# A recommendation tower on one core: each contracted group passes through an SBUF copy on ScalarE before VectorE multiplies it

**Profiler page.** How to read it: one execution, slowest core, us unless ns; L and a number is a source line. 1 busy time by engine, 2 the same in 40 slices (tenths; PEclk the granted TensorE clock), 3 DMA queues, 4 the chain that set the end, 5 groups by cost and what they waited for, 6 DMA issues and landing times.

```text
span 240.9 us, 7188 instructions
## 1 busy us (share of the span) xinstructions
PE 221.8 (92%) x3316; PEld 82.1 (34%) x3317; DVE 171.1 (71%) x183; ACT 16.2 (7%) x25; POOL 107.5 (45%) x117
## 2 busy tenths in 40 slices
PE   8159999399999999999999999999999999999894
PEld 3025433133333333333332333333333333334340
DVE  0197458529888898989899898899889899950201
ACT  2023010000000000000000000000000000000210
POOL 4777777777777777777777770000000000000000
PEclk9959999979999999999999999999999999999999
DMA  3994211892323324141423143030200000000000
GB/s 93 276 256 146 70 27 31 251 305 55 112 42 102 83 63 110 33 117 30 114 35 106 35 113 87 8 90 3 90 3 3 3 0 3 3 3 0 0 0 0
DMA packets 9113, 17.48 MB, mean 73 GB/s; under 512 B 3335, under 2 KB 3335, under 8 KB 9084
## 3 DMA queue, kind: packets, MB, share of 16 engines
q1 hardware_dynamic: 5500, 13.35, 18.0%
q0 software_dynamic: 3584, 3.68, 8.5%
HBM read 17.02 MB, written 0.00 MB: 71 GB/s over the span
## 4 chain that ended last, share of the span: by engine, by line
PE 77%; POOL 13%; issue 5%; DMA 3%; DVE 2%; ACT 0%; SPq 0%; DVEq 0%
PE t_ps L399 42%; PE z_ps L416 22%; POOL emb L244 13%; PE t_ps L448 6%; PE t_ps L456 3%; PE t_ps L384 3%; DMA emb<-tbl,ids_sb 2%; DMA ids_sb<-ids 1%; PE z_ps L461 1%; DVE prod L326 1%; DVE z_sb L316 1%; DVE prod L343 0%; DVE prod L340 0%; ACT y_sb L279 0%; SPq L197 0%
## 5 line engine op out<-in xcount | busy, mean ns | idle before, releaser
L326 DVE TENSOR_TENSOR prod<-t_ps,feat 128x1024 f32<-128x1024 f32 x128 | 151.7, 1220 | 33.2 <-PE t_ps L399 32.4
L399 PE MATMUL t_ps<-feat,k_sb 64*32 64x512 f32 x2048 | 126.5, 594 | 0.0
L244 POOL DMA_INDIRECT emb<-tbl,ids_sb x112 | 107.0, 956 | 35.5 <-issue 33.8
L416 PE MATMUL z_ps<-prod,ones_at 64*32 64x512 f32 x1024 | 68.4, 591 | 1.4 <-DVE z_sb L316 0.9
L399 PEld LDWEIGHTS t_ps<-feat,k_sb 64*32 64x32 f32 x2048 | 37.3, 107 | 67.0 <-issue 65.3
L416 PEld LDWEIGHTS z_ps<-prod,ones_at 64*32 64x32 f32 x1024 | 19.5, 108 | 38.2 <-issue 26.8
L254 ACT ACTIVATE feat<-t_ps 128x512 f32<-128x512 f32 x15 | 9.0, 598 | 155.0 <-PE t_ps L384 154.8
L448 PE MATMUL t_ps<-z_sb,w_sb 128*128 128x512 f32 x32 | 14.0, 595 | 0.0
L384 PE MATMUL t_ps<-ident,emb 128*128 128x128 f32 x56 | 9.6, 297 | 4.2 <-DMA emb<-tbl,ids_sb 4.2
L368 PE MATMUL t_ps<-prod 125*64 125x512 bf16 x20 | 4.7, 447 | 8.2 <-DVE prod L309 8.2
L384 PEld LDWEIGHTS t_ps<-ident,emb 128*128 128x128 f32 x56 | 6.2, 146 | 15.2 <-issue 9.2
(11 more groups left out here) (30 smaller groups left out, 42.0 us busy)
## 6 DMA issues: line engine op xcount, KB each, us to landing
k_sb<-k_tiles SPq DMA_DIRECT2D x16, 512.0 KB, 3.8
emb<-tbl,ids_sb POOLq DMA_INDIRECT x112, 3.2
w_sb<-ids_up SPq DMA_DIRECT2D x2, 512.0 KB, 14.0
z_sb<-dense_z SPq DMA_DIRECT2D x4, 256.0 KB, 5.7
w_sb<-w SPq DMA_DIRECT2D x4, 256.0 KB
prod<-tbl SPq DMA_DIRECT2D x2, 312.5 KB
w_sb<-w SPq DMA_DIRECT2D x1, 512.0 KB
z_sb<-tbl SPq DMA_DIRECT2D x1, 312.5 KB
```

Of the source, the lines that this page charges most:

```text
L244: pool.indirect_dma_start(emb[:, n, t, EMBED * i:EMBED * (i + 1)], None, tables[f], bass.IndirectOffsetOnAxis(ap=ids_sb[:, t, f:f + 1], ax ...
L326: nc.vector.tensor_tensor(prod[:, g % P_SLOTS, :, :], t_ps[:, FILL["group", g] % T_SLOTS, :, :], row_fields, ALU.mult).then_inc(p_made, 1)
L399: last = nc.tensor.matmul(t_ps[a:a + 32, FILL["group", g] % T_SLOTS, side, :], k_sb[at, g, a:a + 32], feat[at, col, :], start=True, stop=T ...
L416: last = nc.tensor.matmul(z_ps[a:a + 32, i, :], ones_at[half, 31 - at:63 - at], prod[half, g % P_SLOTS, side, :], start=(at == 0), stop=(a ...
```

**Old kernel.**

| what | value |
|---|---|
| median of three runs (lowest, highest) | 243.64 us (242.74, 244.13) |
| the profiled execution's own time | 242.7 us |
| its span | 240.9 us |
| TensorE busy | 221.8 us, 92% |
| VectorE busy | 171.1 us, 71% |
| ScalarE busy | 16.2 us, 7% |
| GpSimd busy | 107.5 us, 45% |
| mean granted TensorE clock | 0.979 of full speed |
| product (line 326), 128x1024 from PSUM and SBUF | 128 times, mean 1220 ns |
| subtraction from SBUF alone (line 296, on z_sb) | 512 columns 0.7 us (693 ns), 640 columns 852 ns |
| TensorE waits from 40 us to 222 us | gathered rows 4.2 us, z_sb 0.9 us, product 0.5 us |

**Reference program.**

```python
e = jnp.stack([tbl_f[ids[:, f]] for f in range(32)], axis=1)      # [512, 32, 64]
p = e[:, ROW_IDX]                                                 # [512, 496, 64]
q = e[:, COL_IDX]
z = jnp.einsum('bne,hne,bnh->bn', p, kernel, q)                   # [512, 496]
h = jnp.concatenate([z, dense_ctx], axis=1)                       # [512, 512]
h = jnp.maximum(h @ W_top1 + b_top1, 0.0)                         # 512 wide
h = jnp.maximum(h @ W_top2 + b_top2, 0.0)                         # 256 wide
y = h @ W_top3                                                    # [512, 1]
```

**Change tried.** ScalarE copies every contracted group from its slot in PSUM to one of eight slots in SBUF (`t_sb`), and VectorE multiplies from there. A PSUM slot is free again when that copy is done. The copies of the fields keep their place among the copies of the groups. K is held in a ring of four chunks in place of all sixteen; what its loads wait for is as before. A batch of sums follows five groups behind and not three; the addition of the first round to z_sb moves with it, from ahead of product 68 to ahead of product 70.

```diff
--- before.py
+++ after.py
@@ -55,9 +55,9 @@
 PARTS = 3
 
 
-K_SEMS, T_SLOTS, P_SLOTS = 4, 3, 8
+K_SEMS, T_SLOTS, S_SLOTS, P_SLOTS = 4, 3, 8, 8
 K_LEAD = 3
-SUM_LAG = 3
+SUM_LAG = 5
 F_LEAD = 2
 
 
@@ -120,7 +120,8 @@
         zeros = sb("zeros", [P, BATCH], BF16)
         ones_at = sb("ones_at", [P, 63])
         feat = sb("feat", [P, NK, BATCH])
-        k_sb = sb("k_sb", [P, NG, P])
+        k_sb = sb("k_sb", [P, K_SEMS * CHUNK, P])
+        t_sb = sb("t_sb", [P, S_SLOTS, 2, BATCH])
         prod = sb("prod", [P, P_SLOTS, 2, BATCH])
         z_sb = sb("z_sb", [P, NZ, BATCH])
 
@@ -163,6 +164,7 @@
         f_copied = sem("f_copied")
         k_loaded = [sem(f"k_loaded{i}") for i in range(K_SEMS)]
         t_made = sem("t_made")
+        t_stored = sem("t_stored")
         p_made = sem("p_made")
         summed = sem("summed")
         z_made = sem("z_made")
@@ -187,7 +189,7 @@
         def slot_free(eng, fill):
             if fill >= T_SLOTS:
                 what, n = FILLS[fill - T_SLOTS]
-                eng.wait_ge(p_made if what == "group" else f_copied, n + 1)
+                eng.wait_ge(t_stored if what == "group" else f_copied, n + 1)
 
         block = ctx.enter_context(nc.Block())
 
@@ -209,7 +211,8 @@
             def load_k(q):
                 if q >= K_LEAD:
                     sp.wait_ge(t_made, CHUNK * (q - K_LEAD))
-                sp.dma_start(k_sb[:, CHUNK * q:CHUNK * (q + 1), :], k_tiles[q]).then_inc(k_loaded[q % K_SEMS], 16)
+                at = CHUNK * (q % K_SEMS)
+                sp.dma_start(k_sb[:, at:at + CHUNK, :], k_tiles[q]).then_inc(k_loaded[q % K_SEMS], 16)
 
             def load_weights():
                 sp.wait_ge(ids_short_made, len(rows))
@@ -265,8 +268,20 @@
 
             for k in LOOKED_UP:
                 shorten_ids(k)
-            for k in range(NK):
+            def store(g):
+                act.wait_ge(t_made, g + 1)
+                if g >= S_SLOTS:
+                    act.wait_ge(p_made, g - S_SLOTS + 1)
+                nc.scalar.activation(t_sb[:, g % S_SLOTS, :, :], t_ps[:, FILL["group", g] % T_SLOTS, :, :],
+                                     ACT.Copy).then_inc(t_stored, 1)
+
+            for k in range(LOOKED_UP[1] + 1):
                 copy_fields(k)
+            for what, n in FILLS[2:]:
+                if what == "group":
+                    store(n)
+                else:
+                    copy_fields(n)
             act.wait_ge(w_loaded, 16 * W_DMAS)
             for m in range(0, M1, 2):
                 act.wait_ge(h1_summed, m + 1)
@@ -318,12 +333,12 @@
 
 
             def multiply(g):
-                dve.wait_ge(t_made, g + 1)
+                dve.wait_ge(t_stored, g + 1)
                 if g >= P_SLOTS:
                     dve.wait_ge(summed, (g - P_SLOTS) // BATCH_G + 1)
                 k, j = GROUPS[g]
                 row_fields = feat[:, j:j + 1, :].broadcast_to([P, 2, BATCH]) if j < k else feat[:, k - 1:k + 1, :]
-                nc.vector.tensor_tensor(prod[:, g % P_SLOTS, :, :], t_ps[:, FILL["group", g] % T_SLOTS, :, :], row_fields,
+                nc.vector.tensor_tensor(prod[:, g % P_SLOTS, :, :], t_sb[:, g % S_SLOTS, :, :], row_fields,
                                         ALU.mult).then_inc(p_made, 1)
 
             for k in LOOKED_UP:
@@ -397,7 +412,7 @@
                     at = slice(64 * side, 64 * side + 64)
                     for a in range(0, P, 32):
                         last = nc.tensor.matmul(t_ps[a:a + 32, FILL["group", g] % T_SLOTS, side, :],
-                                                k_sb[at, g, a:a + 32], feat[at, col, :],
+                                                k_sb[at, g % (K_SEMS * CHUNK), a:a + 32], feat[at, col, :],
                                                 start=True, stop=True, tile_position=(64 * side, a))
                 last.then_inc(t_made, 1)
 
```

**Outcome.** Slower: a run takes 3.3% more time than it did.

| | before | after |
|---|---|---|
| median (lowest, highest) | 243.19 us (242.39, 244.13), 4 runs | 251.34 us (250.01, 252.29), 4 runs |
| ratio to before, 95% interval | | 1.033 [1.026, 1.040] |
| profiled execution: own time, span | 242.7, 240.9 us | 250.62, 248.8 us |
| mean granted TensorE clock | 0.979 | 0.959 |
| gather issue on GpSimd, mean of 112 | 956 ns | 1127 ns |

What follows compares the result with a forecast made beforehand. The prediction took TensorE to bound the kernel from 48.7 us until the last contraction, at 1.29 us a group. It summed 243.6 + 0.5 (change of rounds) + 0.3 (end) = 244.4 us and predicted 244.5 us, range 243.2 to 247.5.

Steps and rivals of the forecast that it cites:

- So the stage keeps its length: From 48.7 us until the last contraction: copy and product stay just within TensorE's 1.29 us a group, so nothing is added.
- What is added lies where TensorE waits for the chain: Contraction, copy, product and addition lengthen TensorE's waits only at the change of rounds, 0.5 us, and the end, 0.3 us.
- The strongest way to a slower kernel: VectorE's product from SBUF takes 1.35 us with its gap and sets the pace: 0.06 us times some 118 groups, 251 us.
- the copy was put at 1.05 to 1.2 us: ScalarE's new copy of 1024 columns, from 0.60 us for 512, should stay below 1.29 us a group.
- the product at 1.22 to 1.29: VectorE's product of 1024 columns from SBUF takes 1.22 to 1.29 us, just within TensorE's pace.
- two contractions still take 1.72 us and a batch of sums 0.86: TensorE's work for two groups, with no gap: 1.29 us a group, 1.30 us with the transposes.
- At the change of rounds 0.5 us more waiting was forecast: TensorE's wait for contraction, copy, product and addition into z grows from 0.89 to 1.4 us, 0.5 more.
- at the end 0.3: Last contraction comes 0.86 us earlier, its product 1.1 to 1.2 us later, so the last batch starts 0.3 us later.
- earlier PSUM slots and the K ring had nothing to remove: From 48.7 us until the last contraction TensorE waits for no PSUM slot or K chunk, so they save nothing.
- the lag of five was seen to leave one batch more behind the last contraction: At the end, one more batch of sums stands behind the last contraction, which therefore comes 0.86 us earlier.

**Why the prediction was wrong.**

- **The main cause: gather issues held up by the product with two SBUF operands.** The time went up from 243.19 to 251.34 us. GpSimd asks for the rows of a block by eight gathers, and one issue took 1127 ns on average in place of 956. With the product reading PSUM again, and ScalarE still making a copy of the same size for every group, the issues took 961 ns and the kernel 245.38 us. With nothing but the product's first operand moved to SBUF in the kernel before, the issues took 1075 ns and the kernel 247.72 us, against 242.63 us for the kernel before in the same series. In the profile after, an issue beside gapless products takes 1.97 us in place of 0.94, and the last gather that TensorE waits for, block 7's, is issued at 70.30 us in place of 63.43. TensorE takes up block 7 6.5 us later, which is 6.5 of the 7.9 us between the two spans. Of the 6.5, 5.3 stand already at block 5, 1.1 come from a longer stretch at a granted clock of 0.50 behind it (5.5 us and not 3.2), and 0.2 are the wait for block 7.
- **How far an issue was held.** A gather reads its row numbers from SBUF (`ids_sb`). In the gapless stretch its issue was held by up to 1.97 - 0.94 = 1.03 us, less than one product of 1.22 us. The other direction does not show: a product that began at 66.37 us, beside an issue that ran from 66.14 to 67.08 us, took 1.23 us, with a mean of 1223 ns over all 128. Which part of an issue is held, the reading of the row numbers or another, no run here separates.
- **The step that failed** is "So the stage keeps its length", and with it "What is added lies where TensorE waits for the chain" of contraction, copy and product. The stage is the one from 48.7 us to the last batch of sums, in which TensorE had waited for nothing but 0.9 and 0.5 us. It starts 5.3 us later, and it takes 166.9 us in place of 164.2. Both steps took the start at 48.7 us as given. But 48.7 us is itself the end of a chain of gathers on GpSimd, and behind it block 7 had hardly any slack: last issue at 63.43 us, a landing of 2.4 us (2.43 us for block 7 in the kernel before with the weights late, the DMA engines 12% busy), transposes at 67.27 us, so 1.4 us by this estimate. With both operands of VectorE's product in SBUF the gathers' issues took 1127 ns on average and not 956, and the sum had no term for them, where the trace has 6.5 us.
- **The strongest way to a slower kernel named the right time by luck.** It gave 251 us if VectorE's product, beside ScalarE's and GpSimd's work, grew to 1.35 us and set the pace. The product stayed at 1223 ns. GpSimd gave way (956 to 1127 ns an issue), not VectorE. Its sum was also too large. It set the 1.35 us against 1.29 us a group, and TensorE's pace with the transposes was put at 1.30 us. In the trace of before TensorE goes from the transposes of block 6 at 58.73 us to the last batch at 212.98 us in 154.2 us, with 1.4 us of waits, for 112 groups: 1.36 us a group. By this estimate a product of 1.35 us would have added little.
- **What was right:** the copy was put at 1.05 to 1.2 us and took 1.02, a little less; the product at 1.22 to 1.29 and took 1.22; two contractions still take 1.72 us and a batch of sums 0.86. At the change of rounds 0.5 us more waiting was forecast and 0.3 came; at the end 0.3 and 0.2. That earlier PSUM slots and the K ring had nothing to remove also fits: TensorE waited for neither from 40 us on, before or after.
- **What was missed besides:** at the end the lag of five was seen to leave one batch more behind the last contraction, but not that the same holds at the wait for block 5. TensorE used to make three batches of sums before that wait and now makes two, so 0.86 us that was hidden in the wait now stands behind it. This is read from the two traces; the lag was not changed alone.
- **A rival that fell:** that the time is lost because the rows of block 5 land among 2.5 MB of dense inputs and weights, whose loads start earlier after the change (40.77 us in place of 42.47). With these loads moved to 114 to 119 us the kernel took 241.83 us without the change and 249.62 us with it, still 7.8 us apart. With the first ten products taken from PSUM it took 245.91 us: the gapless burst makes up 3.7 us, and of the rest 2.2 us come from the slower gathers of blocks 6 and 7.
- **Not settled:** with the product back in PSUM the kernel still took 245.38 us, 1.2% [0.5, 1.9] more than before. Its profiled execution, the fastest of four (243.71 us), has a span 1.0 us longer than before. There block 5 is taken up 1.5 us later, because its last gather is issued 0.3 us later and the rows land in 6.43 us and not 5.24. One batch of sums more, 0.86 us, stands behind that wait, and the waits at the change of rounds and for the last product, 0.9 and 0.5 us, are gone. Why the other three executions took 245.1 to 246.9 us stays open.

**What to carry to other kernels.**

Before an operand is moved from PSUM to SBUF, look at what GpSimd does at that time. If it issues gathers and one of them ends a wait, count how many run beside VectorE operations with two SBUF operands, and how gapless these are: here an issue took up to 1.03 us more in the gapless run of ten products, and 0.2 us more on average in the even stage, where 50 of 73 took less than 0.1 us more. A stage in which the bounding engine never waits has a beginning, and what sets that beginning, with the slack of the next deliveries, belongs in the sum.

**What the runs showed of the hardware that was not expected.**

- The slowing is one-sided in this kernel. The gather issues went from a mean of 956 to 1127 ns. The products took 1220 ns on average before and 1223 ns after the change, 1220 ns in the ten that held the gathers most, and 1242 ns at most.
- Gathered rows landed 2.4 to 3.4 us after the last issue of their block with the DMA engines 7 to 17% busy, 3.3 and 4.4 us after it beside a K chunk of 0.5 MB, and 5.2 to 8.5 us after it beside the 2.5 MB of dense inputs and weights. Moving these loads also narrowed the times of the kernel before: 241.29 to 242.11 us over 10 runs, against 241.85 to 245.05 us over the 19 runs of the unmoved kernel on the same chip. It did not narrow those of the kernel after with its first ten products from PSUM: 243.91 to 247.49 us over 10 runs.
- In the wait of 10.4 us TensorE's granted clock went from 1.00 to 0.50 at 45.9 us, and it stayed there through the wait and up to 59.5 us. From the transposes of block 5 to those of block 6 it took 11.1 us and not 10.0 (before, the granted clock was 0.50 from 48.6 to 52.0 us). By an estimate little of that would have come back at a clock of 1.00: block 7's rows landed at 73.71 us, and TensorE was ready for them at about 73.6 us, worked out from the 8.5 us that it took from block 6 to block 7 before.

The windows of the kernel after that show it (stretch, length, busy us of PE, PEld, DVE, ACT, POOL, granted clock, DMA share, GB/s):

```profile
44.00:46.00 2.00, 0.00 (x0) 0.00 (x0) 2.00 (x2) 0.79 (x1) 1.70 (x2) 0.96 0.99 262
46.00:48.00 2.00, 0.00 (x0) 0.00 (x0) 0.04 (x1) 0.00 (x0) 1.70 (x2) 0.50 0.97 263
...
56.00:58.00 2.00, 2.00 (x32) 0.58 (x24) 0.00 (x0) 0.67 (x1) 1.69 (x2) 0.50 0.15 32
```

TensorE was idle from about 43.7 us on; the rows at 0.50 follow that.
